# Splitting the step matrix one batch later, with four of its low parts on another engine and one R_lo moved

## The chip, the cores and the metric

The kernel runs on the 8 cores of one Trainium2 chip. Every core does the whole first layer (its statistics run over all 16 batches) and the second layer for 2 batches of its own; the cores do not speak to each other. The time is the device time of the slowest core, in microseconds (us).

## What is computed

`x` is 16 batches of 512 nodes by 128 features, `adj` a 512x512 matrix. Cut to what matters:

```python
# layer 0: a graph layer with two batch norms over all batches and nodes
A_norm = adj + eye
deg = A_norm.sum(0) + A_norm.sum(1) - diagonal(A_norm)
A_hat = A_norm * rsqrt(deg)[:, None] * rsqrt(deg)[None, :]
agg = einsum('nm,bmd->bnd', A_hat, x)
h = relu(batchnorm(agg @ W1.T + b1))
x = layernorm(x + batchnorm(h @ W2.T + b2))
# layer 1: eight Euler steps, dt = 1/8
h = x @ fc_in_w.T + fc_in_b
a, w_eff = sigmoid(alpha_train)[:, None], (w * clip(d, 0, 1)) @ w.T
for _ in range(8):
    h = h + dt * (a * 0.5 * (adj @ h - h) + h @ w_eff - h + x)
out = layernorm(x + h)
```

One Euler step multiplies `h` from the left by the step matrix P = diag(1 - dt - dt a/2) + diag(dt a/2) adj, adds `h` times R = dt w_eff, and adds dt x. The kernel uses powers of R and the square P2 = P P, so that four steps of two remain.

## The kernel before, in words

Precision comes from splitting: a float32 tile is kept as a high part rounded to fp32r (`_hi`) and a low part, the difference (`_lo`), and a product is three matmuls (hi·hi and the two mixed ones). ScalarE makes most high parts (a copy), GpSimd and VectorE the low parts (a subtraction of two SBUF tiles).

The aggregation stage is a loop over the 16 batches `b`, written out by hand for each engine; each engine works its list in order, and semaphores tie the lists together.

- TensorE, batch b: `aggregate(b)` (12 matmuls of 128x512; the first waits for `X_lo` of that batch), then `hidden(b-1)` (6 matmuls; they wait for the aggregate's parts `ag_hi` and `ag_lo`), and in batches 5 to 10 (`F_FROM`) one `f_mul` (3 matmuls of 128x384). `f_mul(0)` first waits for all four groups of R's powers.
- VectorE, batch b: `agg_scale(b)` (line 755, out of PSUM to `ag_32`), a statistic, `agg_low(b)` (`ag_lo`, line 759), a statistic, then extras: `row_factor` in batch 3 (lines 767 and 768, two instructions of four elements), `add_diagonal` (line 773) into `Pn_32` in batch `PN_FROM - 1` and into `A_T` in batch `PT_FROM - 1`.
- ScalarE, batch b: `agg_high(b)`, two stores of the hidden layer `zT`, `x_high(b+2)` (`X_hi`, line 459), `f_store` in batches 5 to 10, and the step matrix: `eye_scale` in batches `PN_FROM - 2` and `PT_FROM - 2`, `p_high` in batch `PN_FROM`, `pt_high` in batch `PT_FROM`.
- GpSimd, batch b: `x_low(b+2)` (`X_lo`, line 360), then extras: `pt_scale` in batches 1 to 3 (line 364), `r_low(3)` in batch 3 (`R_lo`, line 341), `pn_low` in batches `PN_FROM` and the next (line 367), `pt_low` in batches `PT_FROM + 1` and the next (line 371), and sums for G from batch 8 (line 382).
- SP issues the DMAs: the x tiles go into a ring of four and wait for the `X_lo` of the tile that they replace.

The step matrix is kept twice, as rows (`Pn`) and transposed (`PT`, in `A_T` before it is split). `p_square` multiplies the two; it is TensorE's first use of them and stands behind the last batch's `hidden`. TensorE's first instructions are matmuls that only keep it at work (`wake`) while the transposed adjacency arrives.

Of the kernel before, what the change touches and what calls it, by code (L numbers as in the profile page):

```python
# [17 lines left out]
F32 = mybir.dt.float32  # L18
F32R = mybir.dt.float32r
ALU = mybir.AluOpType  # L20
# [9 lines left out]
GE = "sem-ge"  # L30
# [12 lines left out]
def gnn_core(nc, x, adj_t, adj, vectors, weights, out):  # L43
    B = x.shape[0]
    D = P
    T = adj.shape[1]
# [9 lines left out]
    with ExitStack() as ctx:  # L56
# [3 lines left out]
        def at(name, kb, shape, dt=F32):  # L60
            return nc.alloc_sbuf_tensor_at(name, shape, dt, offset=base + int(kb * 1024))


        def tiles_and_blocks(name, kb):

            both = at(name, kb, [P, T * (N + P)])
            return (both[:, 0:T * N].rearrange("p (t n) -> p t n", t=T),
                    both[:].rearrange("p (t n) -> p t n", t=T)[:, :, 0:P])
# [24 lines left out]
        PT_hi = at("PT_hi", 64, [P, T, N], F32R)  # L93
        PT_lo = at("PT_lo", 72, [P, T, N], F32R)
# [18 lines left out]
        A_T, A_T_blocks = tiles_and_blocks("A_T", 144)  # L113
# [75 lines left out]
        def sem(name):  # L189
            return ctx.enter_context(nc.semaphore(name))  # L190
# [21 lines left out]
        Pn_32_ready, Pn_hi_ready, Pn_ready, PT_32_ready, PT_hi_ready, PT_ready = (sem(n) for n in (  # L212
            "Pn_32_ready", "Pn_hi_ready", "Pn_ready", "PT_32_ready", "PT_hi_ready", "PT_ready"))
# [38 lines left out]
        def z_bank(b, f):  # L252
            return bank[2 + FH * (b % 2) + f]
# [34 lines left out]
        SPLIT_PAIRS = range(1, PAIRS - 1)  # L288


        F_FROM, PN_FROM, PT_FROM = 5, 4, 5


        G_SHARES = {7: 6, 8: 6, 9: 6, 10: 6, 11: 6, 12: 3, 13: 3}
# [35 lines left out]
        def _(pool):  # L330
# [8 lines left out]
            def r_low(k):  # L339
                a, z = POWERS[k]  # L340
                pool.tensor_tensor(R_lo[:, a:z], R_pow[:, a:z], R_hi[:, a:z].bitcast(F32),
                                   ALU.subtract).wait_op(R_hi_ready, k + 1, GE).then_inc(R_ready, 1)
# [16 lines left out]
            def x_low(b):  # L359
                pool.tensor_tensor(X_lo[:, b % 2], x_tile(b), X_hi[:, b % 2].bitcast(F32), ALU.subtract).wait_op(  # L360
                    X_hi_ready, b, GE).then_inc(X_split, 1)

            def pt_scale(t):
                pool.tensor_tensor(A_T[:, t], A_T[:, t], c_row[:], ALU.mult).then_inc(PT_scaled, 1)

            def pn_low(t):
                pool.tensor_tensor(Pn_lo[:, t], Pn_32[:, t], Pn_hi[:, t].bitcast(F32),
                                   ALU.subtract).wait_op(Pn_hi_ready, t + 1, GE).then_inc(Pn_ready, 1)

            def pt_low(t):  # L370
                pool.tensor_tensor(PT_lo[:, t], A_T[:, t], PT_hi[:, t].bitcast(F32),
                                   ALU.subtract).wait_op(PT_hi_ready, t + 1, GE).then_inc(PT_ready, 1)

            def g_add(m):

                pool.wait_ge(g_scaled, m + 1)
                if m:
                    pool.wait_ge(g_added, m)
                for parity in range(min(2, STEPS - m)):
                    top = max(k for k in range(STEPS - m) if k % 2 == parity)  # L380
                    slots = slice(g_slot(top), g_slot(parity) + 1)
                    added = pool.tensor_tensor(G_32[:, slots], G_32[:, slots], g_tmp[:, m % 2, slots], ALU.add)  # L382
                added.then_inc(g_added, 1)

            r_low(1)
            for b in range(B - 2):
                if b == 1:
                    r_low(2)
                x_low(b + 2)
                if b == 1:  # L390
                    pool.wait_ge(Ah_ready, T)
                    pool.wait_ge(c_row_ready, 1)
                    pt_scale(0)
                elif b == 2:
                    pt_scale(1)
                    pt_scale(2)
                elif b == 3:
                    pt_scale(3)
                    r_low(3)
                elif b in (PN_FROM, PN_FROM + 1):  # L400
                    pn_low(2 * (b - PN_FROM))
                    pn_low(2 * (b - PN_FROM) + 1)
                elif b in (PT_FROM + 1, PT_FROM + 2):
                    pt_low(2 * (b - PT_FROM - 1))
                    pt_low(2 * (b - PT_FROM - 1) + 1)
                for m in G_ADDS.get(b, ()):
                    if m == 0:
                        pool.wait_ge(F_evac, STEPS + 1)
                    g_add(m)
# [260 lines left out]
        def _(dve):  # L670
# [19 lines left out]
            def r_powers(k):  # L690

                a, z = POWERS[k]
                dve.wait_ge(R_mm, k + 1)
                src = bank[6 + k % 2][:, 0:(z - a) * D].rearrange("p (m d) -> p m d", d=D)
                scale = DT if k == 0 else 1.0
                dve.tensor_scalar(R_pow[:, a:z], src, scale, None, ALU.mult)
                dve.tensor_scalar(R_hi[:, a:z], src, scale, None, ALU.mult).then_inc(R_hi_ready, 1)
# [45 lines left out]
            def split_fb():  # L743

                n = linked(dve.tensor_scalar(b_32[:], ident[:], 0.0, vec[:, FB:FB + 1], ALU.mult, ALU.add))
                n = linked(dve.tensor_copy(b_hi[:], b_32[:]).wait_op(dve_link, n, GE))
                dve.tensor_tensor(b_lo[:], b_32[:], b_hi[:].bitcast(F32), ALU.subtract).wait_op(dve_link, n, GE)
                dve.tensor_tensor(f_lo[:], f_raw, f_hi[:].bitcast(F32), ALU.subtract).wait_op(
                    fb_hi_ready, 1, GE).then_inc(fb_ready, 1)

            def agg_scale(b):

                if b == 0:
                    dve.wait_ge(dinv_row_ready, 1)
                dve.tensor_tensor(ag_32[:, b % 2], bank[b % 2], dinv_row[:], ALU.mult).wait_op(  # L755
                    agg_done, b + 1, GE).then_inc(ag32_ready, 1)

            def agg_low(b):
                dve.tensor_tensor(ag_lo[:, b % 2], ag_32[:, b % 2], ag_hi[:, b % 2].bitcast(F32), ALU.subtract).wait_op(  # L759
                    ag_hi_ready, b + 1, GE).then_inc(agg_split, 1)  # L760

            def z_stats(b, f):
                return dve.bn_stats(st1[:, f, b], zT[:, f, b]).wait_op(z_stored, FH * b + f + 1, GE)  # L763

            def row_factor():

                n = linked(dve.tensor_tensor(c_rs, rs, c_n, ALU.mult).wait_op(dve_link, c_link, GE))
                dve.tensor_tensor(c1, c_rs, c_d, ALU.add).wait_op(dve_link, n, GE).then_inc(c1_ready, 1)

            def add_diagonal(copy, blocks, scaled, ready):  # L770

                dve.wait_ge(scaled, T)
                dve.tensor_tensor(blocks, blocks, eye_d[:, copy], ALU.add).wait_op(eye_scaled, copy + 1, GE).then_inc(
                    ready, 1)

            def z_stats_psum(b, f):

                dve.bn_stats(st1[:, f, b], z_bank(b, f)).wait_op(z_done, FH * b + f + 1, GE).then_inc(z_read, 1)  # L778

            for b in range(B - 1):  # L780
                agg_scale(b)
                if b >= 2:
                    z_stats(b - 2, 1)
                agg_low(b)
                if b >= 1:
                    z_stats(b - 1, 0)
                if b == 0:
                    r_powers(2)
                    split_fb()
                if b == 2:  # L790
                    r_powers(3)
                if b == 3:
                    row_factor()
                if b == PN_FROM - 1:
                    add_diagonal(0, Pn_32_blocks, Pn_scaled, Pn_32_ready)
                if b == PT_FROM - 1:
                    add_diagonal(1, A_T_blocks, PT_scaled, PT_32_ready)
            z_stats(B - 3, 1)
            agg_scale(B - 1)
            z_stats_psum(B - 2, 0)  # L800
            z_stats_psum(B - 2, 1)
            for f in range(FH):
                z_stats_psum(B - 1, f)
# [499 lines left out]
def build_program(shapes):  # L1303
    nc = bass.Bass("TRN2", target_bir_lowering=False)
    args = [nc.dram_tensor(name, shape, F32, kind="ExternalInput").ap() for name, shape in shapes]
    batches, T = dict(shapes)["x"][0], dict(shapes)["adj"][1]
    out = nc.dram_tensor("out", [P, T, batches // NCORES, P], F32, kind="ExternalOutput").ap()
    gnn_core(nc, *args, out)
    return nc
# [33 lines left out]
```

## Time and profile before

| what | value |
|---|---|
| median of 3 runs | 179.88 us (179.80 to 179.92) |
| the profiled execution's own time | 178.84 us |
| its span, first to last instruction, slowest core (core 7) | 177.3 us |
| spans of the eight cores | 173.4 to 177.3 us |
| busy share of the span: TensorE, VectorE, ScalarE, GpSimd | 93%, 68%, 61%, 43% |
| mean granted TensorE clock, cores 0 to 7 | 0.994, 0.983, 0.982, 0.998, 0.982, 0.994, 0.993, 0.974 |

A row of a timeline gives the start and the duration in us, the engine, line, operation, what is written from what, the shape and the count; in brackets the idle time of the engine just before it and what ended that. Matmuls overlap: the record of one is longer than the spacing of two starts. The granted clock is a share of 2.4 GHz: 1.00 is 2.4 GHz and 0.50 is 1.2 GHz. The stage of the 16 batches lasts to about 90 us; the second layer follows. Times without a core's name are core 7's.

### The profile page before, as it was taken

What the parts mean: (1) busy time and instruction counts of PE and PEld (TensorE: products, weight loads), DVE (VectorE), ACT (ScalarE), POOL (GpSimd) and SP (SyncE); (2) the same over time, 40 slices, a digit from 0 to 9 for tenths busy, and PEclk for the clock granted to TensorE, in tenths of its full rate; (3) what the DMA queues carried; (4) which work ended last, traced back from release to release, by engine and by line L of the source; (5) the groups of instructions that cost most, each with busy time, mean ns of one, the idle gap of its engine ahead of it and who ended that gap; (6) DMA issues with size and microseconds to landing.
All of it is one profiled execution on the core that took longest, in us unless ns stands there. A gap on an engine that the chain in (4) does not pass through costs nothing.

```text
span 177.3 us, 2554 instructions; the slowest of 8 cores (173.4 to 177.3 us)
## 1 busy us (share of the span) xinstructions
PE 165.1 (93%) x833; PEld 135.0 (76%) x833; DVE 121.0 (68%) x267; ACT 107.4 (61%) x235; POOL 75.4 (43%) x87
## 2 busy tenths in 40 slices
PE   4779999998999999999999999999998999999980
PEld 3568886885888888888775556567788999999980
DVE  0359677998586575676877899967998714325584
ACT  2638329949978888867459999934663312112333
POOL 3022245886989987679600000073989000000001
PEclk9975999999999999999999999999999999999997
DMA  3997210320122500000000000000000000000003
GB/s 87 194 337 238 63 64 3 115 56 6 59 63 61 177 0 2 0 4 0 0 0 0 0 0 0 2 4 0 0 0 0 4 0 0 6 0 0 0 4 118
DMA packets 3901, 7.38 MB, mean 42 GB/s; under 512 B 432, under 2 KB 1072, under 8 KB 3760
## 3 DMA queue, kind: packets, MB, share of 16 engines
q1 hardware_dynamic: 3888, 7.22, 14.1%
q8 instruction: 7, 0.11, 0.3%
q14 instruction: 6, 0.05, 0.1%
HBM read 6.69 MB, written 0.52 MB: 41 GB/s over the span
## 4 chain that ended last, share of the span: by engine, by line
PE 70%; DVE 13%; ACT 7%; DMA 4%; issue 3%; POOL 1%; SPq 1%; DVEq 0%; ACTq 0%
PE banks L1002 54%; PE banks L1157 6%; DMA A_T<-adj_t 4%; PE banks L1166 2%; DVE x L897 2%; ACT zT L485 2%; ACT Pn L500 1%; PE banks L1066 1%; PE banks L1096 1%; DVE st_y L979 1%; PE banks L1032 1%; DVE x_lo L904 1%; DVE st_x L881 1%; ACT X_hi L459 1%; ACT zT L580 1%
## 5 line engine op out<-in xcount | busy, mean ns | idle before, releaser
L1002 PE MATMUL banks<-Ah_hi,X_hi 128*128 128x512 f32 x63 | 25.2, 400 | 0.9 <-POOL X_lo L360 0.9
L1002 PE MATMUL banks<-Ah_hi,X_lo 128*128 128x512 f32 x63 | 24.7, 392 | 0.0
L1002 PE MATMUL banks<-Ah_lo,X_hi 128*128 128x512 f32 x63 | 24.6, 391 | 0.0
L360 POOL TENSOR_TENSOR X_lo<-X_ring,X_hi 128x512 fp32r<-128x512 f32 x12 | 15.7, 1311 | 13.2 <-ACT X_hi L459 13.2
L580 ACT ACTIVATE zT<-zT,small 128x1024 f32<-128x1024 f32 (+1 forms) x20 | 19.9, 1056 | 0.4 <-DVE small L816 0.4
L646 ACT ACTIVATE V_hi<-V 128x256 fp32r<-128x256 f32 x16 | 6.4, 418 | 22.6 <-DVE V L948 22.6
L755 DVE TENSOR_TENSOR ag<-banks,dinv_row 128x512 f32<-128x512 f32 x16 | 11.0, 686 | 12.5 <-PE banks L1002 11.4
L763 DVE BATCH_NORM_STATS2 st<-zT 128x6 f32<-128x512 f32 x28 | 19.0, 681 | 0.0
L485 ACT ACTIVATE zT<-banks 128x512 f32<-128x512 f32 x32 | 17.4, 591 | 2.5 <-DVE st L778 2.4
L759 DVE TENSOR_TENSOR ag_lo<-ag,ag_hi 128x512 fp32r<-128x512 f32 x15 | 14.8, 990 | 5.4 <-ACT ag_hi L478 4.4
L478 ACT ACTIVATE ag_hi<-ag 128x512 fp32r<-128x512 f32 x15 | 9.5, 634 | 14.6 <-DVE ag L755 14.6
L1002 PE MATMUL banks<-V_hi,P_hi 128*128 128x256 f32 x64 | 18.1, 283 | 0.0
L1002 PE MATMUL banks<-V_hi,P_lo 128*128 128x256 f32 x64 | 18.1, 283 | 0.0
L1002 PE MATMUL banks<-V_lo,P_hi 128*128 128x256 f32 x64 | 18.1, 283 | 0.0
L446 POOL TENSOR_SCALAR y_out<-y_out,mv_y,rs_y 128x128 f32<-128x128 f32 x1 | 0.8, 786 | 36.5 <-DVE rs_y L981 36.5
L1002 PEld LDWEIGHTS banks<-Ah_hi,X_hi 128*128 128x128 f32 x63 | 12.0, 190 | 3.9 <-POOL X_lo L360 1.6
L948 DVE TENSOR_TENSOR V<-banks,ZB 128x256 f32<-128x256 f32 x12 | 4.9, 425 | 13.8 <-PE banks L1002 13.8
L1002 PEld LDWEIGHTS banks<-Ah_lo,X_hi 128*128 128x128 f32 x63 | 12.0, 190 | 2.7
L1002 PEld LDWEIGHTS banks<-Ah_hi,X_lo 128*128 128x128 f32 x63 | 12.0, 190 | 2.3
L415 POOL TENSOR_TENSOR h_lo<-zT,h_hi 128x512 fp32r<-128x512 f32 x1 | 1.3, 1273 | 27.3 <-DVE h_hi L854 27.3
L382 POOL TENSOR_TENSOR G<-G,g_tmp 128x384 f32<-128x384 f32 (+3 forms) x15 | 12.7, 867 | 0.3
L1002 PEld LDWEIGHTS banks<-V_hi,P_hi 128*128 128x128 f32 x64 | 12.3, 192 | 0.0
(217 smaller groups left out, 469.0 us busy)
## 6 DMA issues: line engine op xcount, KB each, us to landing
X_ring<-x SPq DMA_DIRECT2D x14, 256.0 KB, 2.8
A_T<-adj_t SPq DMA_DIRECT2D x4, 256.0 KB, 5.7
A_n<-adj SPq DMA_DIRECT2D x1, 1024.0 KB, 10.2
X_own<-x SPq DMA_DIRECT2D x2, 256.0 KB, 3.1
out<-y_out SPq DMA_DIRECT2D x4, 128.0 KB, 1.8
raw<-weights SPq DMA_DIRECT2D x1, 320.0 KB, 8.4
vec<-vectors SPq DMA_DIRECT2D x1, 73.5 KB, 3.7
```

Of the source, the lines that this page charges most:

```text
L360: pool.tensor_tensor(X_lo[:, b % 2], x_tile(b), X_hi[:, b % 2].bitcast(F32), ALU.subtract).wait_op(X_hi_ready, b, GE).then_inc(X_split, 1)
L382: added = pool.tensor_tensor(G_32[:, slots], G_32[:, slots], g_tmp[:, m % 2, slots], ALU.add)
L478: act.activation(ag_hi[:, b % 2], ag_32[:, b % 2], ACT.Copy).wait_op(ag32_ready, b + 1, GE).then_inc(ag_hi_ready, 1)
L485: act.activation(zT[:, f, b], z_bank(b, f), ACT.Copy).wait_op(z_done, FH * b + f + 1, GE).then_inc(z_stored, 1)
L580: act.activation(z, z, ACT.Relu, bias=t1[:, f:f + 1], scale=s1[:, f:f + 1]).then_inc(h_ready, 1)
L646: act.activation(V_hi[:, i % 2, t], V_32[:, t], ACT.Copy).wait_op(V_sum, T * i + t + 1, GE).then_inc(V_hi_ready, 1)
L755: dve.tensor_tensor(ag_32[:, b % 2], bank[b % 2], dinv_row[:], ALU.mult).wait_op(agg_done, b + 1, GE).then_inc(ag32_ready, 1)
L759: dve.tensor_tensor(ag_lo[:, b % 2], ag_32[:, b % 2], ag_hi[:, b % 2].bitcast(F32), ALU.subtract).wait_op(ag_hi_ready, b + 1, GE).then_inc ...
L763: return dve.bn_stats(st1[:, f, b], zT[:, f, b]).wait_op(z_stored, FH * b + f + 1, GE)
L948: dve.tensor_tensor(V_32[:, t], src.rearrange("p (b d) -> p b d", d=D), bias.unsqueeze(1).broadcast_to([P, OWN, D]), ALU.add).wait_op(V_mm ...
L1002: done = pe.matmul(dst, w, m, start=begin, stop=end, skip_group_check=shared)
L1157: last = pe.matmul(o_bank(j, e), W2_32[:, f], zT[:, f, 2 * j], start=f == 0, stop=f == FH - 1).wait_op(h_ready, relu_count(j, f, 2), GE)
```

## The change

`PN_FROM` goes from 4 to 5 and `PT_FROM` from 5 to 6, which moves ScalarE's and VectorE's work on both copies by one batch, and GpSimd's on the rows too. `pt_low` leaves GpSimd (two each in batches 6 and 7) and becomes a VectorE instruction, one in each of batches 7 to 10, behind that batch's second statistic. `r_low(3)` moves from GpSimd's batch 3, behind `pt_scale(3)`, to its batch 4, behind `x_low(6)`. TensorE's and SP's lists stay as they are.

```diff
-        F_FROM, PN_FROM, PT_FROM = 5, 4, 5
+        F_FROM, PN_FROM, PT_FROM = 5, 5, 6
...
         def _(pool):
...
-            def pt_low(t):
-                pool.tensor_tensor(PT_lo[:, t], A_T[:, t], PT_hi[:, t].bitcast(F32),
-                                   ALU.subtract).wait_op(PT_hi_ready, t + 1, GE).then_inc(PT_ready, 1)
...
                 elif b == 3:
                     pt_scale(3)
+                elif b == 4:
                     r_low(3)
                 elif b in (PN_FROM, PN_FROM + 1):
                     pn_low(2 * (b - PN_FROM))
                     pn_low(2 * (b - PN_FROM) + 1)
-                elif b in (PT_FROM + 1, PT_FROM + 2):
-                    pt_low(2 * (b - PT_FROM - 1))
-                    pt_low(2 * (b - PT_FROM - 1) + 1)
...
         def _(dve):
...
+            def pt_low(t):
+                dve.tensor_tensor(PT_lo[:, t], A_T[:, t], PT_hi[:, t].bitcast(F32),
+                                  ALU.subtract).wait_op(PT_hi_ready, t + 1, GE).then_inc(PT_ready, 1)
...
                 if b == PT_FROM - 1:
                     add_diagonal(1, A_T_blocks, PT_scaled, PT_32_ready)
+                if PT_FROM < b <= PT_FROM + T:
+                    pt_low(b - PT_FROM - 1)
```

## Rows read from the trace of the kernel before

**Rows 1.** The page of core 7: its head, and the chain by engine.

```profile
span 177.3 us, 2554 instructions; the slowest of 8 cores (173.4 to 177.3 us)
...
PE 70%; DVE 13%; ACT 7%; DMA 4%; issue 3%; POOL 1%; SPq 1%; DVEq 0%; ACTq 0%
```

**Rows 2.** TensorE's waits, whole span: us in total, times, longest.

```profile
PE banks L1002 <- POOL X_lo L360: 0.9, 2, 0.6
```

**Rows 3.** Timeline of VectorE, batch 3 and the start of batch 4.

```profile
36.79 0.92 DVE L767 TENSOR_TENSOR small<-small 128x4 f32<-128x4 f32 x1
37.75 1.21 DVE L768 TENSOR_TENSOR small<-small 128x4 f32<-128x4 f32 x1
38.88 0.68 DVE L773 TENSOR_TENSOR Pn<-Pn,eye_d 128x512 f32<-128x512 f32 x1
39.48 0.68 DVE L755 TENSOR_TENSOR ag<-banks,dinv_row 128x512 f32<-128x512 f32 x1
```

**Rows 4.** Timeline of GpSimd, batch 3 and X_lo(6) of batch 4.

```profile
36.40 1.29 POOL L360 TENSOR_TENSOR X_lo<-X_ring,X_hi 128x512 fp32r<-128x512 f32 x1 [0.68 <-ACT X_hi L459]
37.65 1.29 POOL L364 TENSOR_TENSOR A_T<-A_T,c_row 128x512 f32<-128x512 f32 x1
38.89 1.82 POOL L341 TENSOR_TENSOR R_lo<-R_pow,R_hi 128x512 fp32r<-128x512 f32 x1
42.40 1.50 POOL L360 TENSOR_TENSOR X_lo<-X_ring,X_hi 128x512 fp32r<-128x512 f32 x1 [1.68 <-ACT X_hi L459]
```

**Rows 5.** Timeline of ScalarE, X_hi(6).

```profile
41.69 0.63 ACT L459 ACTIVATE X_hi<-X_ring 128x512 fp32r<-128x512 f32 x1
```

**Rows 6.** Timeline of TensorE: first matmuls of hidden(4), f_mul(0), aggregate(6), hidden(5), f_mul(1), aggregate(7).

```profile
41.03 0.39 PE L1002 MATMUL banks<-ag_hi,W_hi 128*128 128x512 f32 x1
...
42.64 0.33 PE L1002 MATMUL banks<-R_hi,f_hi 128*128 128x384 f32 x1
...
43.95 0.50 PE L1002 MATMUL banks<-Ah_hi,X_hi 128*128 128x512 f32 x1 [0.62 <-POOL X_lo L360]
...
46.81 0.39 PE L1002 MATMUL banks<-ag_hi,W_hi 128*128 128x512 f32 x1
...
48.17 0.33 PE L1002 MATMUL banks<-R_hi,f_hi 128*128 128x384 f32 x1
...
48.69 0.40 PE L1002 MATMUL banks<-Ah_hi,X_hi 128*128 128x512 f32 x1
```

**Rows 7.** Core 3, timelines of GpSimd, VectorE and TensorE, same place.

```profile
35.72 1.30 POOL L341 TENSOR_TENSOR R_lo<-R_pow,R_hi 128x512 fp32r<-128x512 f32 x1
...
35.72 1.85 DVE L773 TENSOR_TENSOR Pn<-Pn,eye_d 128x512 f32<-128x512 f32 x1
...
41.95 0.50 PE L1002 MATMUL banks<-Ah_hi,X_hi 128*128 128x512 f32 x1 [0.62 <-POOL X_lo L360]
```

**Rows 8.** Timelines of GpSimd and TensorE: X_lo(10) and aggregate(10).

```profile
59.51 1.29 POOL L360 TENSOR_TENSOR X_lo<-X_ring,X_hi 128x512 fp32r<-128x512 f32 x1
...
62.61 0.40 PE L1002 MATMUL banks<-Ah_hi,X_hi 128*128 128x512 f32 x1
```

**Rows 9.** Core 4, early: timeline of TensorE; slices (stretch, then PE to POOL, PEclk, DMA).

```profile
9.16 1.07 PE L1032 MATMUL banks<-wake,ones 128*128 128x512 f32 x2 [2.29 <-DMA A_T<-adj_t]
...
9.00:10.00 1.00, 0.84 (x2) 0.52 (x3) 0.88 (x3) 0.89 (x3) 0.00 (x0) 0.65 1.12 385
...
12.00:13.00 1.00, 1.00 (x8) 1.00 (x8) 0.97 (x5) 0.00 (x0) 0.00 (x0) 0.64 1.22 371
```

**Rows 10.** Core 0, early: timeline of TensorE, and one slice.

```profile
12.31 0.30 PE L1025 MATMUL banks<-R_hi,node_hi 128*128 128x128 f32 x1 [0.81 <-DVE node_lo L724]
...
12.00:13.00 1.00, 0.69 (x4) 0.58 (x4) 1.00 (x3) 1.00 (x3) 0.15 (x1) 1.00 1.08 336
```

**Rows 11.** Timeline of TensorE at the low clock, two starts.

```profile
16.72 0.63 PE L1048 MATMUL banks<-Ah_lo,X_hi 128*128 128x512 f32 x1
17.15 0.63 PE L1002 MATMUL banks<-Ah_hi,X_hi 128*128 128x512 f32 x1
```

## The prediction

> **What bounds the kernel now.** I read the page first. The chain that ended last is TensorE for 70% of the span and the eight cores end between 173.4 and 177.3 us, so an edit that touches neither TensorE's order nor something TensorE waits for costs nothing [rows 1]. The second view is the list of TensorE's waits, which says where it is late at all: the one row of it that lies in batches 1 to 15 is X_lo, 0.9 us in two pieces, the longest 0.6 [rows 2]. Third, the timeline says where that piece sits: aggregate(6) begins at 43.95, while f_mul(0) before it began at 42.64 and such a product takes 0.52 (48.17 to 48.69), so TensorE was ready at 43.16 and lost 0.79 us [rows 6].
>
> Backwards from there the reader should see one chain through three engines. X_lo(6) ran on GpSimd from 42.40 to 43.90 [rows 4]. Its X_hi(6) began on ScalarE at 41.69 [rows 5], behind the aggregate's high part, which waited for VectorE's agg_scale(4) at 39.48 [rows 3]. VectorE came to that late: two row-factor instructions of four elements took 0.92 and 1.21 us, then the addition into Pn took 0.60 until the next start [rows 3]. The two ends, 37.71 and 38.96, fall on the ends of two GpSimd instructions, 37.69 and 38.94 [rows 3, 4]: here a VectorE instruction with both inputs in SBUF waits until GpSimd's current one is over.
>
> **Part 1: the addition into Pn leaves batch 3.** With PN_FROM at 5 it moves to batch 4, and the one into A_T to batch 5. The two row-factor instructions keep their wait, since X_lo(5) and pt_scale(3) stay where they are on GpSimd [rows 4]. So agg_scale(4) starts at 38.88 and not 39.48, and X_hi(6) at 41.09: 0.60 earlier [rows 3, 5]. ScalarE's batch 3 keeps its length, as one group of diagonal scalings goes and the other comes. X_lo(6) started 0.71 after X_hi(6) did [rows 4, 5], so it now starts at 41.80. I keep its 1.50 us, since the addition that now stands in batch 4 has the place that the other had; without contention it would be the 1.29 of its neighbour [rows 4]. It ends at 43.30.
>
> **Part 2: the last R_lo moves behind X_lo(6).** This is the costly edit. In before, r_low(3) ran at 38.89 and filled a pause of GpSimd, 1.68 us of which were left [rows 4]. In the new order it is issued after x_low(6), in batch 4, and GpSimd works in order. But f_mul(0) in TensorE's batch 5 waits for all four R_lo, and aggregate(6) stands behind f_mul(0). So R_lo(3) starts at 43.30. Its price is bounded by two rows: 1.82 on core 7, where the addition into Pn began in the same hundredth (38.88 against 38.89) [rows 3, 4], and 1.30 on core 3, where R_lo got through first [rows 7]. With that addition gone I take 1.30, so it ends at 44.60. From X_lo's end to TensorE's start it took 0.05 (43.90 to 43.95) [rows 4, 6]; f_mul(0) starts at 44.65, and aggregate(6) 0.52 later, at 45.17. Against 43.95 this is **+1.22 us**, and TensorE has no later named wait in this stage that could give it back [rows 2]. Ends: with 1.29 and 1.30 it is +1.01; with 1.50 and 1.82 it is +1.74.
>
> The Trainium skill, page "SBUF — State Buffer", section "Who interferes with whom", states that a VectorE instruction with two SBUF inputs and a GpSimd instruction that reads SBUF share a port that the first to issue holds for its whole length. By that rule R_lo behind such an addition would take 1.30 + 0.68 = 1.98 and the high end would be +1.90; the row of core 7 shows 1.82, and the row decides [rows 3, 4, 7]. The same rule speaks against the next part, which puts four more such instructions on VectorE.
>
> **Part 3: PT_lo from GpSimd to VectorE, batches 7 to 10.** GpSimd loses four subtractions that nothing waited for there. VectorE gains four of 128x512 with both inputs in SBUF. The nearest rows are the addition of that shape: 0.68 alone and 1.85 behind a GpSimd instruction [rows 3, 7]. Cover: X_lo(10) ended at 60.80 and TensorE took it at 62.61, 1.81 us of slack per batch [rows 8]. A VectorE late by 1.85 delays agg_scale by at most that, less its own idle time between batches; a GpSimd held up loses one 0.68. I take nothing. If the cover were gone, it would be the excess over 1.81 in each of four batches. The last PT_lo is then due in batch 10, while p_square, its first reader, comes after batch 15.
>
> **Part 4: the high parts one batch later.** p_high moves to ScalarE's batch 5 and pt_high to batch 6, behind X_hi(8); each is four copies like X_hi(6), recorded at 0.63 [rows 5], so 2.5 us at most. They delay only what follows, agg_hi and X_hi of batch 7, and what of them doesn't fit into one batch of TensorE (4.74 us, 43.95 to 48.69) lies inside the 1.81 [rows 6, 8]. Pn_lo moves to GpSimd's batches 5 and 6, behind X_lo(7) and X_lo(8). Cost nothing. No DMA and no work of SP changes: the X loads wait for X_lo, and those of later batches stay early by the same slack.
>
> **Part 5: TensorE's clock.** hidden(4) took 1.61 (41.03 to 42.64) where hidden(5) took 1.36 (46.81 to 48.17), because its ag_lo was late; with VectorE 0.60 earlier that 0.25 goes, and hidden(4) is issued by 42.39 [rows 6]. Its last product is recorded 0.16 beyond that (0.39 of record for a spacing of 0.23), so TensorE idles from about 42.55 to 44.65: an estimate of **2.1 us**. What an idle time does is shown early in the trace. Core 4 idled 2.29 before 9.16, and the granted clock then fell from 2.4 to 1.2 GHz (1.00 to 0.50): the first and last of four slices read 0.65 and 0.64 with 0.50 between, 0.70 + 2.00 + 0.72 = 3.42 us low [rows 9]. Core 0 idled 0.81 and stayed at 1.00 [rows 10]. An idle time of 2.1 is far nearer the first, so I take the fall. At the low level a 128x512 product starts every 0.43 (16.72 to 17.15) [rows 11], against 1.36 / 6 = 0.227 at the high [rows 6]: 3.42 us hold 7.9 products instead of 15.1 and lose 3.42 x (1 - 0.227 / 0.43) = **1.61 us**. The other end is 0. Everything else only gains slack while TensorE is slow.
>
> **Sum.** -0.60 for the addition is already inside the +1.22; with 1.61 it is +2.83. The profiled execution took 178.84 us (177.3 span and 1.5 around it), so it would take 181.67. The runs shown have a median of 179.88, 1.04 above it, and I add the same to them: **182.71 us**. Its own range is 182.5 (+1.01 and 1.61) to 183.2 (+1.74 and 1.61).
>
> **Rivals.**
> *The clock holds.* 2.1 us is less than the 2.29 that stands ahead of a fall, and no row lies between it and the 0.81 that left the clock alone [rows 9, 10]. Then +1.22: 181.10, within 180.9 to 181.6.
> *The slowest core already pays.* On core 3, R_lo began as the addition did and went first; the addition took 1.85, and aggregate(6) came 6.23 after R_lo's start (35.72 to 41.95), against 5.06 on core 7 (38.89 to 43.95) [rows 4, 6, 7]. If the core that sets the runs' time is of that kind, 1.17 of the loss is there already: +0.05, and 1.66 with the clock, so 179.93 or 181.54. One core of eight shows it, and three runs within 0.12 us speak for one order in all of them.
> *Faster.* The row-factor pair holds VectorE for 2.09 us, 36.79 to 38.88 [rows 3]. Should the new order let both through ahead of GpSimd, at no cost at all, agg_scale(4) could start up to 2.09 earlier still, R_lo(3) would end at 42.51, and aggregate(6) would start at 43.08: at most -0.87 us, 179.0, with no idle time for the clock to fall in. It decides where R_lo(3) ends before 43.38 (43.95 less 0.52 and 0.05). Against it: neither the pair nor those two GpSimd instructions move.
> *VectorE's four subtractions bite.* Only beyond 1.81 us of delay in a batch; each tenth beyond it would come on top of 182.71.
>
> **How the numbers follow.** The forecast 0.58, the clock holding 0.18, the slowest core already paying 0.08 with the fall and 0.04 without, faster 0.06, still slower than the range 0.06. The likeliest gives 182.71. From 180.9 to 183.3 all are held but the last three kinds, 0.16 together. Within 0.2% (0.36 us, about what a measurement of this kernel can tell from no change) only the 0.04 falls; faster 0.06; slower 0.90.
>
> **What would show it.** Right: TensorE waiting for R_lo about 2.1 us ahead of f_mul(0) and no longer for X_lo at aggregate(6); R_lo(3) directly behind X_lo(6) on GpSimd, near 1.3 us; agg_scale(4) directly behind the row factors; the granted clock at 0.50 soon after 45 for some 3.4 us on the slowest core; no wait of TensorE in batches 7 to 15. Wrong: R_lo done when TensorE comes to f_mul(0), or products spaced 0.227 all through batches 6 and 7, or a new wait for X_lo in batches 9 to 12.

## The result, and the profile after

The changed kernel takes 182.70 us (median of 6 runs, 181.59 to 183.36) against 179.84 of before (6 runs): a ratio of 1.0154, 95% interval 1.0122 to 1.0186, so 2.86 us or 1.5% slower. Ratios and intervals, here and below, leave out executions in a slower state, in which the granted clock of a whole die is lower; medians hold all executions.

The page of the slowest core, core 0. The last row is the granted clock in 40 slices of 4.5 us; the same row on before's page dips in its first slices alone. The row of core 0 shows full speed there, but its products then start 0.42 to 0.43 apart, as at 1.2 GHz [rows 11], until about 18.6 us: the row does not show the low clock ahead of its first rise (two of these products stand behind the page's rows). The chain and most of the page are as before; the dip in the eleventh slice is new.

```profile
span 181.1 us, 2554 instructions; the slowest of 8 cores (175.1 to 181.1 us)
...
PEclk9999999999699999999999999999999999999997
...
16.47 0.63 PE L1048 MATMUL banks<-Ah_lo,X_hi 128*128 128x512 f32 x1
16.89 0.63 PE L1002 MATMUL banks<-Ah_hi,X_hi 128*128 128x512 f32 x1
```

TensorE's waits (us in total, times, longest). The long wait for X_lo [rows 2] is gone and a wait for R_lo of 2.2 us is new; what is left of X_lo is the short one of batch 3.

```profile
PE banks L1002 <- POOL R_lo L341: 2.2, 1, 2.2
...
PE banks L1002 <- POOL X_lo L360: 0.2, 1, 0.2
```

VectorE's timeline, batches 3 to 5. agg_scale(4), line 749 now, starts behind the row factors; the addition into Pn stands in batch 4, where it is as short as alone. The two row factors still take 0.93 and 1.21 us, as in [rows 3].

```profile
36.99 0.93 DVE L761 TENSOR_TENSOR small<-small 128x4 f32<-128x4 f32 x1
37.95 1.21 DVE L762 TENSOR_TENSOR small<-small 128x4 f32<-128x4 f32 x1
39.08 0.68 DVE L749 TENSOR_TENSOR ag<-banks,dinv_row 128x512 f32<-128x512 f32 x1
...
40.46 0.69 DVE L753 TENSOR_TENSOR ag_lo<-ag,ag_hi 128x512 fp32r<-128x512 f32 x1
...
41.67 0.67 DVE L767 TENSOR_TENSOR Pn<-Pn,eye_d 128x512 f32<-128x512 f32 x1
...
43.64 1.61 DVE L753 TENSOR_TENSOR ag_lo<-ag,ag_hi 128x512 fp32r<-128x512 f32 x1
```

GpSimd's timeline answers to [rows 4]: R_lo now runs behind X_lo(6), in 1.25 us, and the pause ahead of X_lo(6) has grown from 1.68 to 2.86.

```profile
41.99 1.49 POOL L360 TENSOR_TENSOR X_lo<-X_ring,X_hi 128x512 fp32r<-128x512 f32 x1 [2.86 <-ACT X_hi L453]
43.45 1.25 POOL L341 TENSOR_TENSOR R_lo<-R_pow,R_hi 128x512 fp32r<-128x512 f32 x1
```

TensorE's timeline answers to [rows 6]: the first product of aggregate(3), the last of hidden(4), f_mul(0), aggregate(6) and its spacing at the low clock, and aggregate(7).

```profile
30.23 0.50 PE L1002 MATMUL banks<-Ah_hi,X_hi 128*128 128x512 f32 x1 [0.24 <-POOL X_lo L360]
...
42.39 0.39 PE L1002 MATMUL banks<-ag_lo,W_hi 128*128 128x512 f32 x1
44.96 0.41 PE L1002 MATMUL banks<-R_hi,f_hi 128*128 128x384 f32 x1 [2.18 <-POOL R_lo L341]
...
45.56 0.40 PE L1002 MATMUL banks<-Ah_hi,X_hi 128*128 128x512 f32 x1
...
46.43 0.63 PE L1002 MATMUL banks<-Ah_hi,X_hi 128*128 128x512 f32 x1
46.85 0.63 PE L1002 MATMUL banks<-Ah_hi,X_lo 128*128 128x512 f32 x1
...
51.81 0.39 PE L1002 MATMUL banks<-Ah_hi,X_hi 128*128 128x512 f32 x1
```

The same place of before began so (core 7, aggregate(3)):

```profile
30.03 0.50 PE L1002 MATMUL banks<-Ah_hi,X_hi 128*128 128x512 f32 x1 [0.25 <-POOL X_lo L360]
```

Two spacings carry the result, and they are free of what a core loses in its first 20 us. From aggregate(3) to aggregate(6) it was 43.95 - 30.03 = 13.92 and is 45.56 - 30.23 = 15.33: **+1.41**. From aggregate(6) to aggregate(7) it was 4.74 and is 51.81 - 45.56 = 6.25: **+1.51**. From there on both kernels are alike: 18.04 from aggregate(8) to aggregate(12) in both. Together +2.92 on this core, against 2.86 between the medians of the runs. The two profiled executions themselves differ by 3.8 us of span (177.3 and 181.1). The rest of that lies ahead of aggregate(3), 0.20, and behind the last hidden layer, 0.66, where the cores of before alone differ by 0.8 (89.6 to 90.4).

The second spacing is the clock. Slices of core 0 (stretch, then PE to POOL, PEclk, DMA): the granted clock is at 0.50, the 1.2 GHz level, from about 46.0 to 49.4.

```profile
45.00:46.00 1.00, 1.00 (x5) 0.94 (x6) 1.00 (x3) 0.28 (x3) 0.82 (x1) 1.00 0.56 209
46.00:47.00 1.00, 1.00 (x4) 0.78 (x3) 1.00 (x1) 1.00 (x5) 0.47 (x1) 0.51 0.00 0
47.00:49.00 2.00, 2.00 (x7) 1.51 (x6) 0.01 (x1) 1.50 (x3) 1.98 (x2) 0.50 0.49 131
49.00:50.00 1.00, 1.00 (x5) 0.81 (x4) 0.00 (x0) 0.00 (x0) 0.54 (x1) 0.78 0.00 0
```

The eight cores of this one execution can be compared. All wait 2.2 us for R_lo. On cores 0, 2, 3, 4 and 5 the clock falls behind it, and aggregate(6) to (7) takes 6.02 to 6.25; on 1, 6 and 7 it does not fall, and they take 4.64 to 4.65. Core 6 (f_mul(0), aggregate(6) and (7), and one slice behind the wait):

```profile
41.17 0.41 PE L1002 MATMUL banks<-R_hi,f_hi 128*128 128x384 f32 x1 [2.20 <-POOL R_lo L341]
...
41.77 0.39 PE L1002 MATMUL banks<-Ah_hi,X_hi 128*128 128x512 f32 x1
...
46.42 0.40 PE L1002 MATMUL banks<-Ah_hi,X_hi 128*128 128x512 f32 x1
...
42.00:44.00 2.00, 2.00 (x10) 1.65 (x9) 1.23 (x2) 1.97 (x6) 1.44 (x2) 1.00 0.16 31
```

There aggregate(6) to (7) takes 4.65, so the fall costs 6.25 - 4.65 = 1.60 us. The time is that of the slowest core, and the three slowest (181.1, 180.9 and 180.0 us) are all among those that fell. They were also the three latest at aggregate(3) (30.23, 30.28 and 29.52).

PT_lo on VectorE (line 771), by tile: shortest, median and longest in ns, first and last start. No wait of TensorE stands in batches 7 to 15.

```profile
L771 DVE TENSOR_TENSOR PT_lo<-A_T,PT_hi x4: 674/1415/1626, 57.9 to 72.0; 128x512 fp32r<-128x512 f32 x4
```

### The profile page after: what moved, and what is told of

It reads as the page before. It is cut to its first block, busy times and chain, and to the rows that moved or that the text cites. A ratio compares the mean times of both kernels' runs of the same rounds, so it can differ in the third digit from the quotient of the medians.

```text
span 181.1 us, 2554 instructions; the slowest of 8 cores (175.1 to 181.1 us)
## 1 busy us (share of the span) xinstructions
PE 167.7 (93%) x833; PEld 137.0 (76%) x833; DVE 127.2 (70%) x271; ACT 107.5 (59%) x235; POOL 69.3 (38%) x83
## 4 chain that ended last, share of the span: by engine, by line
PE 70%; DVE 14%; ACT 6%; DMA 4%; issue 2%; POOL 2%; SPq 1%; DVEq 0%; ACTq 0%
PE banks L1002 55%; PE banks L1157 6%; DMA A_T<-adj_t 4%; PE banks L1166 2%; DVE x L897 1%; PE banks L1032 1%; ACT zT L479 1%; DVE ag_lo L753 1%; DVE ag L749 1%; PE banks L1066 1%; PE banks L1096 1%; DVE st_y L979 1%; ACT x_hi L618 1%; DVE x_lo L904 1%; DVE st_x L881 1%
## 5 line engine op out<-in xcount | busy, mean ns | idle before, releaser
L1002 PE MATMUL banks<-Ah_hi,X_hi 128*128 128x512 f32 x63 | 26.0, 412 | 0.2 <-POOL X_lo L360 0.2
L1002 PE MATMUL banks<-Ah_lo,X_hi 128*128 128x512 f32 x63 | 25.5, 405 | 0.0
L1002 PE MATMUL banks<-Ah_hi,X_lo 128*128 128x512 f32 x63 | 25.4, 403 | 0.0
L753 DVE TENSOR_TENSOR ag_lo<-ag,ag_hi 128x512 fp32r<-128x512 f32 x15 | 15.7, 1046 | 3.3 <-ACT ag_hi L472 2.1
L1002 PEld LDWEIGHTS banks<-Ah_hi,X_hi 128*128 128x128 f32 x63 | 12.5, 199 | 3.1 <-POOL X_lo L360 0.7
L1002 PEld LDWEIGHTS banks<-Ah_hi,X_lo 128*128 128x128 f32 x63 | 12.5, 199 | 2.5
L378 POOL TENSOR_TENSOR G<-G,g_tmp 128x384 f32<-128x384 f32 (+3 forms) x15 | 13.6, 926 | 0.3
L1002 PEld LDWEIGHTS banks<-V_hi,P_lo 128*128 128x128 f32 x64 | 12.3, 192 | 0.0
```

The lines of the kernel that those rows point to most:

```text
L1002: done = pe.matmul(dst, w, m, start=begin, stop=end, skip_group_check=shared)
```

## The experiments

Each was timed in 5 rounds against before on the same chip; the last kernel of the table had another chip than the rest of the experiments. The table has the slowest core's two spacings and, for reference, the two kernels; the sections below show the rows.

| kernel | us, median | ratio to before, 95% interval | aggregate(3) to (6) | (6) to (7) |
|---|---|---|---|---|
| before | 179.84 | | 13.92 | 4.74 |
| changed | 182.70 | 1.0154 (1.0122 to 1.0186) | 15.33 | 6.25 |
| last R_lo back | 178.69 | 0.9958 (0.9928 to 0.9989) | 13.32 | 4.74 |
| last R_lo moved alone | 183.00 | 1.0191 (1.0141 to 1.0242) | 16.13 | 6.06 |
| TensorE kept busy in the wait | 181.33 | 1.0109 (1.0068 to 1.0150) | 15.39 | 4.63 |
| PT_lo on VectorE alone | 179.32 | 0.9989 (0.9957 to 1.0022) | 13.93 | 4.74 |
| R_lo back, row factors late | 178.13 | 0.9932 (0.9898 to 0.9966) | 12.93 | 4.64 |
| before, row factors late | 178.81 | 0.9952 (0.9920 to 0.9983) | 12.90 | 4.66 |
| R_lo back, row factors late, early products | 177.15 | 0.9876 (0.9832 to 0.9920) | 12.92 | 4.64 |
| before, row factors late, early products | 176.63 | 0.9851 (0.9788 to 0.9914) | 12.90 | 4.67 |

### The change with the last R_lo back in batch 3

```diff
                 elif b == 3:
                     pt_scale(3)
-                elif b == 4:
                     r_low(3)
```

> The change with the last R_lo back in GpSimd's batch 3, all else as changed. Theory (R_lo's place is the whole loss, by a wait of 2.2 us and the clock that falls behind it): f_mul(0) waits for nothing, the granted clock stays at 1.00 in the middle of the stage, aggregate(6) waits about 0.4 us for X_lo(6), which comes 0.6 earlier than in before; 179.2 us against 179.84 of before (-0.6). Rival (PT_lo on VectorE, or the high parts one batch later, costs part of it): between 180.3 and 182.7, and a wait of TensorE in batches 7 to 15.

It took 178.69 us. Core 4's first products of aggregate(3), f_mul(0) and aggregate(6):

```profile
31.18 0.50 PE L1001 MATMUL banks<-Ah_hi,X_hi 128*128 128x512 f32 x1 [0.25 <-POOL X_lo L360]
...
43.55 0.33 PE L1001 MATMUL banks<-R_hi,f_hi 128*128 128x384 f32 x1
...
44.50 0.50 PE L1001 MATMUL banks<-Ah_hi,X_hi 128*128 128x512 f32 x1 [0.26 <-POOL X_lo L360]
```

f_mul(0) waits for nothing, the wait for X_lo(6) is 0.26 where it was 0.62, and no clock falls in the middle on any core. So one line of the change holds the whole loss, and what is left of the change is a gain: aggregate(6) comes 0.60 earlier than in before (13.3 after aggregate(3) on all eight cores, where before has 13.9 on seven). By the ratio the kernel is 0.4% under before, with an interval of 0.1 to 0.7%, or 0.2 to 1.3 us. The 0.6 is shown by the spacing. A finer reading of the time isn't possible, as the cores' early losses vary by several us: aggregate(3) begins at 26.05 to 31.18 on the eight cores of this trace.

### Before with the last R_lo moved alone

```diff
                 elif b == 3:
                     pt_scale(3)
-                    r_low(3)
                 elif b in (PN_FROM, PN_FROM + 1):
+                    if b == 4:
+                        r_low(3)
                     pn_low(2 * (b - PN_FROM))
```

> The kernel before with one edit: the last R_lo goes behind X_lo(6) in batch 4, ahead of the Pn low parts. Theory: X_lo(6) stays at its place, R_lo ends 1.3 after it, f_mul(0) waits about 2.5 us, aggregate(6) comes 1.9 later than in before and the clock falls for 3.4 us (1.7): 183.4 us. Rival (the loss comes from PT_lo or the shifted batches): 179.8 to 180.5, no wait above 1 us at f_mul(0).

It took 183.00 us. The wait list of core 5:

```profile
PE banks L1003 <- POOL R_lo L341: 2.6, 1, 2.6
```

aggregate(6) comes 16.13 after aggregate(3), 2.2 later than in before. On core 0, the only one whose clock held, it is 15.92, so the wait makes 2.0 of this; the other 0.2 is the clock, which on core 5 had already fallen during f_mul(0). On seven of the eight cores it fell, on core 4 for 6.8 us and on the others for 3.4. The one edit gives the whole loss. Where the clock held, the spacing is 0.6 longer than in the changed kernel (15.92 against 15.33), because without the shifted batches X_lo(6) is 0.6 later; the times of the two kernels are too close to tell apart.

### The change with TensorE kept busy in the wait

```diff
                 if i == 0:
+                    pe.wait_ge(R_hi_ready, len(POWERS))
+                    for _ in range(9):
+                        pe.matmul(f_bank(0), ones[:], wake[:], start=True, stop=True)
                     pe.wait_ge(R_ready, len(POWERS))
```

> The change with nine extra 128x512 products of constants (results overwritten) on TensorE ahead of f_mul(0), 2.0 us of work in the wait for R_lo. Theory (1.4 of the loss is the wait, 1.6 to 1.7 the clock): no granted clock of 0.50 between 30 and 100 us, f_mul(0) at the same time as in the changed kernel; 181.2 us. Rival (the clock costs nothing, because something else limits the batches behind it): 182.7 us, as the changed kernel.

It took 181.33 us. Core 3: the nine products, f_mul(0), aggregate(6) and (7), and a slice behind them.

```profile
42.95 2.20 PE L1077 MATMUL banks<-wake,ones 128*128 128x512 f32 x9
45.33 0.41 PE L1002 MATMUL banks<-R_hi,f_hi 128*128 128x384 f32 x1 [0.18 <-issue]
...
45.93 0.40 PE L1002 MATMUL banks<-Ah_hi,X_hi 128*128 128x512 f32 x1
...
50.56 0.40 PE L1002 MATMUL banks<-Ah_hi,X_hi 128*128 128x512 f32 x1
...
45.00:47.00 2.00, 1.82 (x9) 1.52 (x9) 2.00 (x3) 1.22 (x5) 1.36 (x2) 1.00 0.37 119
```

The wait is as long as before the extra work (15.39 against 15.33), but no core's clock falls in the middle, and aggregate(6) to (7) is back at 4.63. By the medians this returns 182.70 - 181.33 = 1.4 us; the intervals of the two ratios overlap, so it is the spacings that separate the two terms. On the changed kernel's slowest core about 1.4 us are the wait and about 1.6 the clock behind it.

### Before with PT_lo on VectorE alone

```diff
-                elif b in (PT_FROM + 1, PT_FROM + 2):
-                    pt_low(2 * (b - PT_FROM - 1))
-                    pt_low(2 * (b - PT_FROM - 1) + 1)
...
                 if b == PT_FROM - 1:
                     add_diagonal(1, A_T_blocks, PT_scaled, PT_32_ready)
+                if PT_FROM < b <= PT_FROM + T:
+                    pt_low(b - PT_FROM - 1)
```

> The kernel before with one edit: PT_lo on VectorE, one in each of batches 6 to 9, and not on GpSimd. Theory (hidden in 1.8 us of slack of X_lo): 179.8 us, within 0.3 of before, single PT_lo between 0.68 and 1.9 us, no wait of TensorE in batches 7 to 15. Rival (VectorE and GpSimd hold each other up and X_lo comes late): 180.5 us or more.

It took 179.32 us, a ratio whose interval holds 1. PT_lo stands in batches 6 to 9 here, one earlier than in the changed kernel. Core 0: PT_lo by tile, and TensorE's waits for X_lo, which are those of [rows 2].

```profile
L770 DVE TENSOR_TENSOR PT_lo<-A_T,PT_hi x4: 674/929/1240, 51.4 to 64.3; 128x512 fp32r<-128x512 f32 x4
```
```profile
PE banks L1001 <- POOL X_lo L360: 0.9, 2, 0.6
```

### The row factors later

```diff
-                if b == 3:
+                if b == 11:
                     row_factor()
```

First in the kernel with the last R_lo back:

> The first experiment's kernel (last R_lo back in batch 3) with VectorE's two row-factor instructions moved from batch 3 to batch 11. Theory (what still makes X_lo(6) late is these two waiting 0.9 and 1.2 us for GpSimd's current instruction): agg_scale(4) comes about 1.8 us earlier, TensorE waits for no X_lo at aggregate(6), which comes 0.45 earlier than in the first experiment and 1.04 earlier than in before; 178.7 us where before has 179.8. Rival (VectorE is late for another reason, the pair only stands in the gap): aggregate(6) as in the first experiment, no gain beyond it.

Then in the kernel before:

> The kernel before with one edit: the row-factor pair in batch 11. Theory: the addition into Pn now meets X_lo(5) on GpSimd and waits for it, agg_scale(4) still comes about 1.2 earlier, TensorE waits for no X_lo at aggregate(6); 1.04 less than before, 178.8 us. Rival (the wait only moves from the pair to the addition): aggregate(6) within 0.3 of before's place, 179.5 to 179.8 us.

They took 178.13 and 178.81 us. In both, aggregate(6) comes 12.9 after aggregate(3), 1.0 earlier than in before, and TensorE waits for no X_lo there: the two instructions of four elements were what made VectorE late. In the kernel before, the addition into Pn then takes 1.44 us beside GpSimd instead of 0.68, and that is short enough.

But the first of the two lost part of it again. Core 3, from aggregate(12) to the last hidden layer, with the first products of aggregate(14) and (15):

```profile
69.90 0.39 PE L1001 MATMUL banks<-Ah_hi,X_hi 128*128 128x512 f32 x1
...
78.22 0.50 PE L1001 MATMUL banks<-Ah_hi,X_hi 128*128 128x512 f32 x1
...
82.60 0.50 PE L1001 MATMUL banks<-Ah_hi,X_hi 128*128 128x512 f32 x1
...
86.81 0.59 PE L1065 MATMUL banks<-ag,raw 128*128 128x512 f32 x1
```

That is 16.91 us, and in before with the same edit it is 16.32 (core 7):

```profile
70.86 0.39 PE L1002 MATMUL banks<-Ah_hi,X_hi 128*128 128x512 f32 x1
...
87.18 1.02 PE L1066 MATMUL banks<-ag,raw 128*128 128x512 f32 x2
```

Records of 0.50 and the longer spacing ahead of them mark two late starts of 0.3 us. The pair itself shows why. In the first kernel (core 3) it begins just behind GpSimd's X_lo and takes 1.22 and 0.94; in before with the same edit (core 7) it begins 0.32 ahead of GpSimd's X_lo and takes 0.14 and 0.16. On the other cores of each it takes the same.

```profile
71.75 1.29 POOL L360 TENSOR_TENSOR X_lo<-X_ring,X_hi 128x512 fp32r<-128x512 f32 x1 [0.98 <-ACT X_hi L452]
71.83 1.22 DVE L760 TENSOR_TENSOR small<-small 128x4 f32<-128x4 f32 x1
73.09 0.94 DVE L761 TENSOR_TENSOR small<-small 128x4 f32<-128x4 f32 x1
...
76.87 1.30 POOL L360 TENSOR_TENSOR X_lo<-X_own,X_hi 128x512 fp32r<-128x512 f32 x1 [2.16 <-ACT X_hi L452]
```
```profile
72.30 0.14 DVE L767 TENSOR_TENSOR small<-small 128x4 f32<-128x4 f32 x1
72.48 0.16 DVE L768 TENSOR_TENSOR small<-small 128x4 f32<-128x4 f32 x1
72.62 1.29 POOL L360 TENSOR_TENSOR X_lo<-X_ring,X_hi 128x512 fp32r<-128x512 f32 x1 [1.40 <-ACT X_hi L459]
```

Counted from the start of aggregate(12), the pair begins at 1.93 us in the first and at 1.44 in the second (71.83 - 69.90 and 72.30 - 70.86). In the first, X_lo(14) then ends at 78.17, right ahead of aggregate(14): the slack is used up. VectorE comes to the pair half a us late in that kernel; it had PT_lo in batches 7 to 10, 0.67 to 1.60 us each. That PT_lo and not the shifted batches made it late was not tested by itself. So I had taken the pair for free there and it wasn't.

### Extra products in the early idle time

```diff
             r_power(0)
+            wake_clock(9)
             pe.wait_ge(adj_t_in[T - 2], 16)
```

First in the kernel with R_lo back and late row factors, then in the kernel before with late row factors:

> The kernel with the late row factors plus nine extra products of constants on TensorE ahead of its wait for the transposed adjacency, 2.0 us of work in an idle time of 2.3 to 3.2 on the slower cores. Theory (an idle time of over 2 us costs the clock wherever it stands): no granted clock of 0.50 before 100 us on the cores that wait there, 1.6 to 3.3 us off the slowest cores, and 1.5 on to the cores that don't wait, which have room; 176.5 us. Rival (the early fall has another cause, or the extra work only delays): 178.5 us or more.

> The kernel before with two edits: the row-factor pair in batch 11, and nine extra products of constants on TensorE ahead of its wait for the transposed adjacency; PT_lo stays on GpSimd and the batches of the step matrix where they were. Theory (in the kernel of the experiment before, PT_lo on VectorE and the pair in batch 11 together used up the slack of X_lo, 0.6 us in batches 14 and 15): aggregate(12) to the last hidden layer 16.32 and not 16.93, no early fall of the clock; 176.5 us. Rival (the 0.6 comes from the pair alone): 177.1 us.

They took 177.15 and 176.63 us. The second beats both kernels: 1.5% (0.9 to 2.1) under before. It was not timed against the changed kernel; by the two ratios to before it is about 3.0% under it (0.9851 / 1.0154 = 0.970). Its page (core 1) has no dip of the clock, and its eight cores end within 1.2 us, where those of before end within 3.9. Part of this is paid by the early cores: aggregate(3) begins at 26.8 to 28.5 on its cores, where it was 26.0 to 30.0 in before.

```profile
span 175.0 us, 2572 instructions; the slowest of 8 cores (173.8 to 175.0 us)
...
PEclk9999999999999999999999999999999999999999
```

The first was expected at 176.5; it came 0.65 above that, and the second, which has PT_lo and the batches of the step matrix where they were, lacks the 0.6 of the late starts: aggregate(12) to the last hidden layer is 16.92 in the one and 16.32 in the other.

## Why the prediction held, point by point, and where a step missed

- **What bounds the kernel.** TensorE's list, late at aggregate(6), by the chain through VectorE's row factors. Shown: with the pair moved, the wait is gone.
- **Part 1, 0.60 earlier.** Shown by the kernel with R_lo back: 13.32 against 13.92.
- **Part 2, R_lo behind X_lo(6).** The place and the order were right; the size was a little low. The step that failed is "from X_lo's end to TensorE's start it took 0.05" carried over to R_lo: R_lo ended at 44.70 (43.45 + 1.25) and f_mul(0) started at 44.96, 0.26 later, 0.21 more than I took. The row I took was of a wait carried by the product itself, while f_mul(0) waits in an instruction ahead of it; I put the 0.21 down to that, untested. A second step missed by less: f_mul(0) took 0.60 (44.96 to 45.56) where I had 0.52, as its first product behind the idle time took 0.25 to the next start and not 0.17. X_lo and R_lo were 0.10 quicker than worked out. Together (0.21 + 0.08 - 0.10) that is the 0.19 by which the term, 1.41, exceeds 1.22; the idle time was 2.18, not 2.1.
- **The port.** R_lo took 1.25 with no VectorE instruction of two SBUF inputs beside it when it began (a statistic of one input was running), so the low bound was the right choice of the two. The Trainium skill's rule (page "SBUF — State Buffer", section "Who interferes with whom"), that the first to issue holds the shared port, agrees: VectorE's ag_lo(5) began 0.19 after R_lo and took 1.61 instead of 0.69.
- **Parts 3 and 4, nothing.** PT_lo alone changed nothing that can be measured, the kernel with R_lo back has both parts and loses nothing, and no wait stands in batches 7 to 15. But the cover of 1.81 us was nearer its end than I said: PT_lo took 1.4 us in the median, and in the kernel with R_lo back the pair in batch 11 brought a loss of 0.6.
- **Part 5, the clock.** On the slowest core the fall came, lasted 3.4 us and cost 1.60 to 1.61, as worked out. What I argued from two idle times, 0.81 and 2.29, holds for the slowest core and not for each: the same 2.2 us left three of eight cores at 2.4 GHz. The rival of the holding clock was true there. Nor does the length decide elsewhere: in before with R_lo moved alone the clock held behind 2.56 us on core 0, and on core 2 it fell early in the program, at 13.2 us, where no idle time since its rise had been longer than 0.96. So the fall was likely and not certain, and that the slowest core was one of the five is in part luck. What decides it stays open.
- **The sum.** 2.83 was forecast and 2.86 measured, by two errors that nearly cancel: part 2 was 0.19 too small, and the clock's 1.61 counted 0.10 too much, because aggregate(6) to (7) of before was itself 4.74 and not 4.64 (it began with a late start that the change removes). That the two cancel is luck. The slowest core's own 2.92 is 0.06 above the runs.
- **The slowest core already pays.** Core 3 of before did (15.10 from aggregate(3) to (6)); in the changed kernel all eight have 15.3 to 15.5, so that tie between VectorE and GpSimd is gone.

## What to carry to other kernels

Before an instruction is moved behind another in an engine's list, find who waits for it and when: R_lo left a pause that was free and went behind the one instruction that was late, ahead of a reader whose place did not move. An idle time of TensorE of some 2 us can be paid twice, once as the wait and once in the clock behind it (on five of eight cores here, and on seven where it was 2.6), and a few products that fill it took the second half away. A shift of work to an engine with slack should be charged by what its instructions take beside the other engine's, here 1.4 us in the median and not 0.7.

## What the runs showed of the hardware that I had not expected

- Equal idle times of TensorE do not give equal clocks: 2.18 to 2.22 us before f_mul(0) in all eight cores of one execution, the granted clock at 0.50 afterwards on five of them and at 1.00 on three.
- VectorE instructions of four elements with two SBUF inputs took 0.9 and 1.2 us beside GpSimd's and 0.14 and 0.16 with GpSimd idle; the chain of a whole batch hung on them.
- f_mul(0) began 0.26 us after the R_lo that it waited for had ended, aggregate(6) of before 0.05 after its X_lo.
